# Second convolution: the squares behind the ReLU of the edge features, and a unit's sums in two halves in the front of TensorE's turn

**Profile.** One profiled execution on the slowest core, in us unless ns is written; L12 is line 12 of the kernel. 1 busy time (PEld: TensorE's weight loads), 2 busy tenths in 40 slices (PEclk: granted clock), 3 DMA queues, 4 the chain that ended last, 5 costly groups with the idle time before them and its releaser, 6 DMA issues.

```text
span 5428.6 us, 53392 instructions
## 1 busy us (share of the span) xinstructions
PE 3238.9 (60%) x14690; PEld 2199.3 (41%) x14690; DVE 2913.3 (54%) x5819; ACT 1589.8 (29%) x2921; POOL 3448.9 (64%) x3212
## 2 busy tenths in 40 slices
PE   5863433433327888886544444447666666666699
PEld 4642212221216666664333333336444444443443
DVE  8975555555535666664443444334555555555354
ACT  4521101101005555553333333322222222222200
POOL 8878888888873333333788888873666666666300
PEclk8876666666668888888555555557666666666799
DMA  5532222222224443331111111115333333333499
GB/s 171 190 80 16 17 16 17 16 16 16 16 14 169 154 153 147 125 143 73 19 18 19 19 18 19 19 16 215 73 73 73 73 73 73 73 73 73 168 422 390
DMA packets 464458, 481.10 MB, mean 89 GB/s; under 512 B 391164, under 2 KB 391664, under 8 KB 430544
## 3 DMA queue, kind: packets, MB, share of 16 engines
q1 hardware_dynamic: 73128, 412.30, 20.5%
q0 software_dynamic: 390400, 67.21, 12.5%
q10 hardware_dynamic: 808, 0.17, 0.0%
HBM read 295.54 MB, written 180.90 MB: 88 GB/s over the span
## 4 chain that ended last, share of the span: by engine, by line
PE 29%; POOL 12%; issue 10%; DVE 10%; DMA 6%; ACT 2%; POOLq 0%; DVEq 0%; ACTq 0%; SPq 0%
POOL e_buf L482 6%; PE bank L1208 5%; POOL agg_tab L488 5%; PE bank L1342 3%; PE bank L1356 3%; PE bank L1200 2%; PE bank L1357 2%; PE bank L1322 2%; PE bank L1319 2%; DVE area L768 2%; DMA e_buf<-x_tab,g_idx 2%; PE bank L1188 2%; PE bank L1206 2%; DVE m_stat L761 2%; PE bank L1376 1%
## 5 line engine op out<-in xcount | busy, mean ns | idle before, releaser
L488 POOL DMA_INDIRECT agg_tab<-v_buf,s_idx x400 | 819.0, 2048 | 424.9 <-issue 247.3
L503 POOL DMA_INDIRECT y_tab<-v_buf,to_i x400 | 808.4, 2021 | 152.8 <-issue 143.4
L1238 PE MATMUL bank<-blk,e_buf 125*64 125x500 f32 x800 | 292.8, 898 | 758.6 <-DVE e_buf L743 758.6
L482 POOL DMA_INDIRECT e_buf<-agg_tab,g_idx x400 | 498.8, 1247 | 190.8 <-issue 120.1
L497 POOL DMA_INDIRECT area<-in_x,end_i x400 | 535.8, 1340 | 127.5 <-issue 121.8
L482 POOL DMA_INDIRECT e_buf<-x_tab,g_idx x400 | 497.2, 1243 | 134.8 <-issue 104.0
L1314 PE MATMUL bank<-ident,e_buf 125*128 125x125 f32 x400 | 109.1, 427 | 758.6 <-DVE e_buf L867 469.2
L1238 PEld LDWEIGHTS bank<-blk,e_buf 125*64 125x64 f32 x800 | 89.7, 205 | 925.1 <-issue 844.6
L761 DVE TENSOR_REDUCE m_stat<-area 128x8 f32<-128x512 f32 x400 | 272.2, 681 | 338.2 <-ACT area L1072 330.8
L1200 PE MATMUL bank<-ident,area 128*128 128x128 f32 x2000 | 325.2, 315 | 211.5 <-DVE area L768 207.9
L538 POOL TENSOR_SCALAR m_stat<-m_stat 128x32 f32<-128x32 f32 (+1 forms) x400 | 92.9, 232 | 552.2 <-DVE m_stat L761 492.4
(11 more groups left out here) (188 smaller groups left out, 7072.2 us busy)
## 6 DMA issues: line engine op xcount, KB each, us to landing
agg_tab<-wide SPq DMA_DIRECT2D x52, 992.0 KB, 12.1
area<-y_tab SPq DMA_DIRECT2D x48, 1024.0 KB, 9.4
y_tab<-wide SPq DMA_DIRECT2D x24, 1024.0 KB
area<-in_x SPq DMA_DIRECT2D x24, 1024.0 KB, 8.2
x_tab<-area SPq DMA_DIRECT2D x24, 1024.0 KB, 4.2
blk<-agg_tab SPq DMA_DIRECT2D x24, 1024.0 KB, 7.4
blk<-x_tab SPq DMA_DIRECT2D x48, 512.0 KB, 4.1
blk<-agg_tab SPq DMA_DIRECT2D x48, 512.0 KB, 5.5
```

The costliest lines, as they stand in the source:

```text
L482: g.indirect_dma_start(out=rows[:, b, k, e, :], out_offset=None, in_=tab[0:N, :], in_offset=bass.IndirectOffsetOnAxis(ap=g_idx[:, b, e, k: ...
L488: g.indirect_dma_start(out=tab[:, :], out_offset=bass.IndirectOffsetOnAxis(ap=s_idx[:, b, e, k:k + 1], axis=0), in_=vals[:, b, k, e, :], i ...
L503: g.indirect_dma_start(out=y_tab[:, :], out_offset=bass.IndirectOffsetOnAxis(ap=to_i[:, e, t:t + 1], axis=0), in_=vals[:, t // GT % 2, t % ...
L1238: last = t_.matmul(psum[2 + h][e * D:(e + 1) * D, 0:4 * P], hw[:, b, 2 * h + k, 1 - e, :], a_same[h][:, 2 * e + k, :], start=k == 0, stop= ...
```

**Timings so far.**

| | before |
|---|---|
| time, median of 3 (lowest to highest) | 5430.17 us (5429.69 to 5431.26) |
| the profiled execution: its time, its span | 5430.31 us, 5428.6 us |
| granted clock of TensorE, mean | 0.693 of full speed |
| busy: PE, DVE, ACT, POOL | 60%, 54%, 29%, 64% |
| matmuls of `r_sums`, first and last start (L1356) | 3795.6 us, 5101.2 us |
| the first convolution's loop, a part of it | 2700 to 3600 us |

**Computes.**

```python
h = relu(layernorm(x))
x = x + L0(h)                      # two edge sums, then four layers of tanh(layernorm(h @ W + b))
h = relu(layernorm(x))
# L1, twice, as conv1 and conv2:
z = concat([h[dst], h[src], edge_attr])
m = sigmoid(z @ Wf + bf) * softplus(z @ Ws + bs)
agg = segment_sum(m, dst, n)
agg = (agg - mean(agg)) * rsqrt(var(agg) + eps) * gamma + beta      # over all nodes
h = relu(agg + h)
# output: x + h of conv2
```

**Change tried.** ScalarE issues `r_squares(n - 1)` right behind the ReLU of the edge features instead of at the end of its turn. TensorE issues the two halves of `r_sums(n - 2)` in `c_front`: the first between the transposes and the product with the edge attributes, the second between the edge product and the key rows of the next group. No instruction is added or taken away.

```diff
@@ ScalarE, c_body
                     a.activation(zt[:, 0:Q * P], psum[2][:, 0:Q * P], ACT.Relu).then_inc(S["c_zt"], 1)
+                    if i and past(n, 1) and (not isinstance(n, int) or n - 1 < NU):
+                        r_squares(n - 1, 1 - b)
...
                         c_results(n - 1, 1 - b)
                     if i and past(n, 2):
                         r_results(n - 2, b)
-                    if i and past(n, 1) and (not isinstance(n, int) or n - 1 < NU):
-                        r_squares(n - 1, 1 - b)
@@ TensorE
+                def r_sums(m, b, q):
+                    bank, part = psum[1 + 2 * q], slice(q * W, (q + 1) * W)
+                    if q == 0:
+                        pe.wait_ge(S["r_row"], 1)
+                        pe.wait_ge(S["r_p"], m + 1)
+                        pe.wait_ge(S["r_h"], m + 1)
+                    wait(pe, S["r_out"], 2 * (m - 1) + q + 1 if past(m, 1) else 0)
+                    t_.matmul(bank[:, :], ones3[:, :], t_row[:, 0].rearrange("p c d -> p (c d)"),
+                              start=True, stop=False)
+                    t_.matmul(bank[:, :], ident[:, :], r_a[b][:, part], start=False, stop=False)
+                    t_.matmul(bank[:, :], ident[:, :], r_x[b][:, part], start=False, stop=True)\
+                        .then_inc(S["r_sum"], 1)
@@ c_front
                     last.then_inc(S["c_ht"], 1)
+                    if i and past(n, 2):
+                        r_sums(n - 2, b, 0)
                     pe.wait_ge(S["c_atc"], c + 1)
...
                     last.then_inc(S["c_z"], 1)
+                    if i and past(n, 2):
+                        r_sums(n - 2, b, 1)
@@ behind c_back
-                def r_sums(m, b):
...
-                def c_back_and_unit(n, b, c_back=c_back):
-                    c_back(n, b)
-                    if past(n, 1):
-                        r_sums(n - 1, 1 - b)
-
-                one_behind(pe, EG, c_front, c_back_and_unit if i else c_back)
+                one_behind(pe, EG, c_front, c_back)
                 pe.wait_ge(S["c_same"], EG * (i + 1))
                 if i:
+                    for m in range(EG - 2, NU):
+                        for q in range(2):
+                            r_sums(m, m % 2, q)
                     pe.wait_ge(S["r_out"], 2 * NU)
```

**Outcome.** New time over old: 0.9583, so faster.

| | before | after |
|---|---|---|
| time, median of 4 | 5430.43 us | 5205.76 us (5194.25 to 5209.84) |
| ratio, 95% interval | | 0.9583 (0.9566 to 0.9599) |
| the profiled execution: its time, its span | 5430.31 us, 5428.6 us | 5202.53 us, 5200.8 us |
| granted clock of TensorE, mean | 0.693 | 0.714 |
| busy: PE, DVE, ACT, POOL | 60%, 54%, 29%, 64% | 59%, 56%, 30%, 67% |

The kernel became 224.7 us faster, 4.2%. From the transposes of one group (L1314 before, L1327 after) to those of the group six turns on, the traces have 163.88 us before (4384.66 to 4548.54 us) and 135.24 us after (4387.64 to 4522.88 us), that is 27.3 and 22.5 us a turn.

A forecast was written before the change was run, and what follows sets the result against it. One chain through TensorE's sums, ScalarE's squares and VectorE bounds the 27.0 us turn; cut, GpSimd sets 22.3 us, 4.7 less. Over 47 turns 221 us, less a few at the ends: 5430 - 215 = 5215 us, range 5175 to 5275.

The forecast's parts named there:

- The main cause: Loop through TensorE, ScalarE and VectorE: one unit's sums delay the next unit's squares, 27.0 us a turn; the change cuts it.
- GpSimd as the next limit: GpSimd's loop, longest of the four left: 21.6 us of issuing plus some scatter wait, taken as 22.3 us a turn.
- Its part over 21.6 us: GpSimd's turn, taken as 22.3 us: some of its wait of up to 3.2 us for scatters to land should stay.
- TensorE's own turn: TensorE's loop: 17.6 us, up to 19.5 at clock 0.50, and about 1 us for ScalarE's eviction of the values: 20.5 us.
- the chain by the messages: One of the four loops left after the change, running over two turns: about 20.7 us each.
- The way to a slower kernel: ScalarE, held at the squares, evicts later; TensorE waits about 0.5 us at each half: 28 us a turn, 5479 us; slower: 0.03.

**Why the prediction was right.**

The kernel took 5205.76 us, 225 us less than before; 5215 us with a range of 5175 to 5275 us was predicted.

- **The main cause, as forecast.** Before, a node unit's squares stood on ScalarE behind the evictions of the unit before, and these behind that unit's sums at the end of TensorE's turn. So TensorE's 17.6 us and then 9.4 us of the squares and VectorE's inverse root, scaling and next rows ran one after the other, a turn of 27.0 us, although the two units don't need each other. With the squares behind the ReLU instead, VectorE's work runs beside TensorE's. With only the squares moved, the kernel took 5231.1 us, 201 of the 225 us; VectorE's wait for them, 12.3 us a turn, was gone.
- **GpSimd as the next limit, as forecast.** It was put at 22.3 us a turn, from the 21.6 us that the first convolution's loop takes with GpSimd issuing all the time, and came out at 22.5. (The turn before was read as 27.0 us, while six of them average 27.3; the two small errors nearly cancel.) That it sets the turn was shown by leaving two of its eight gathers a turn out: after the change that gave 96 us (5110.19 us), before it 12.6 us (5419.73 beside 5432.35 us), hardly more than the spread of the runs of before.
- **Its part over 21.6 us was given to the wrong cause.** The prediction kept some of the scatters' wait to land, 3.2 us a turn before. That wait all but went, 6.1 us in 1000. Instead the gathers grew from 1.245 to 1.352 us, 0.86 us a turn, because they are now issued during VectorE's long operations with two inputs in SBUF: with the one of 128 x 1024 that scales the unit cut to 128 x 64, the gather that had taken 1.81 us took 1.24, and the mean fell to 1.294 us. The size was right by luck.
- **TensorE's own turn was mis-sized.** It was bounded from 17.6 to 20.5 us, by the clock that the rows of before show. It measured 12.2 to 13.5 us in 33 of 43 turns and 16.8 to 17.1 us in the other 10; in one of the short ones the full clock comes 4.7 us into the turn and not 15.1. As GpSimd is longer than either, this moved nothing in the sum: the 10 turns are at most 23.0 us long. The 20.7 us that the chain by the messages was given stand without a working, and no run takes that chain by itself; nothing hung on them.
- **The second half of the change was given no gain, and has one.** With only the sums moved into the front, the kernel took 5297.28 us, 135 us less than before, though the loop was still closed. TensorE's part of it fell from 17.7 us to 12.2 to 13.3 us in 28 of 40 turns, which take 22.2 to 25.0 us; in the other 12 the clock came late, with 16.6 to 17.0 us of matmuls, and they take 26.6 to 27.0 us. With both halves put behind the edge product the clock rose after 7.1 us, the turn was 23.9 us and the time 5272.39 us. On top of the squares' move the sums' move is worth 25 us. The two don't add, 201 and 135, because GpSimd's 22.5 us ends both gains. What makes the clock rise sooner is open: with the squares moved alone, the sums at the end as before, TensorE's matmuls took 13.2 to 14.2 us in 26 of 42 turns.
- **The way to a slower kernel did not occur.** ScalarE is held at the squares up to 5.9 us a turn, for VectorE's subtraction of the mean, but it has that time: later it waits up to 9.8 us for rows to land.

**What to carry to other kernels.**

When one engine is idle for exactly the time in which another works, look for an instruction that stands behind work it doesn't need, and move that instruction alone before anything else; then read the next limit from a stage where it already rules, here GpSimd's 21.6 us in the first convolution. TensorE's busy time at half clock isn't a floor for the changed kernel: here the same matmuls took 17.7 us a turn before and 12.2 to 13.5 us in most turns after, and where the loop was still closed through TensorE the earlier clock was worth up to 5 us a turn. Moving either its matmuls or another engine's work can bring that about, so the clock is to be read again in each new trace.

**What the runs showed of the hardware.**

VectorE's operations with two inputs in SBUF lengthen GpSimd's indirect gathers that are issued during them: 0.69 us of a scaling were left when a gather was issued, and it took 0.60 us longer. In the kernel after, a scaling of 128 x 1024 started at 4401.06 us and ended at 4402.28, and the gather issued at 4401.59 took 1.81 us instead of 1.21. Scatters are lengthened too: issued 0.29 us into such an operation of 1.23 us, one took 2.82 us instead of 2.02. Gathers issued during the reduction of the squares (128 x 1024) stayed at 1.21 us, and those issued during a comparison that has one input in PSUM at 1.24. The Trainium skill, "SBUF — State Buffer", "Who interferes with whom", says that a VectorE instruction with two inputs in SBUF contends with a GpSimd instruction that reads SBUF and that a reduction never does on this chip; these runs agree, 1.81 against 1.21 us. The same section of the Trainium skill infers that a `tensor_tensor` does not stall descriptor generation, since that needs the write side. For these gathers, which read their row numbers from SBUF, the measurement differs and decides: those issued during a `tensor_tensor` of 125 x 512 took 1.55 us on average.

TensorE's clock stayed at half for 15.1 us of matmuls without a gap in a turn of before, and its matmuls took 17.7 to 17.9 us in each of 36 turns. With the unit's sums (128 x 512 matmuls) near the front of the turn it rose after 4.7 to 7.1 us in the turns shown. With the sums at the end as before and only ScalarE's squares moved it rose 7.6 us into one turn. With the sums alone moved it rose late in 12 of 40 turns with the order unchanged, and in the kernel after in 10 of 43. So the order of the matmuls is not all that decides, and these runs don't show what does.
